# Max-plus stage: one of GpSimd's four tiles of f gets its rows by accumulating DMA, and GpSimd's region grows to 1840 tokens

## The diff under test

A_WIDE goes from 976 to 960 and V_WIDE from 992 to 976, so that GW, the rest of the 16384 tokens, goes from 1600 to 1840. GpSimd's fourth tile of f (LAST) has its first row added by GpSimd as before; for every later d the row is added by a DMA that reads x of this d from DRAM, one row for all partitions, and accumulates into the running value in SBUF. The DMA for d is issued when the maximum of d - 1 is done, and GpSimd waits for it after the three adds of the other tiles for d. All maxima stay on GpSimd. The rows for the other three tiles are loaded as before.

```diff
--- before.py
+++ after.py
@@ -32,7 +32,7 @@
 SEL = PARTS * UNIT
 ROWS = SEL + PARTS
 BIG = 3.4028234663852886e38
-A_WIDE, V_WIDE = 976, 992
+A_WIDE, V_WIDE = 960, 976
 
 
 def steps(eng, n, body):
@@ -810,6 +810,7 @@
         a_summed, a_relued, v_summed, v_maxed = sem("t_a_summed"), sem("t_a_relued"), sem("t_v_summed"), sem("t_v_maxed")
         a_out, v_out = [sem("t_a_out0"), sem("t_a_out1")], [sem("t_v_out0"), sem("t_v_out1")]
         grow_in = [sem("t_grow_in0"), sem("t_grow_in1")]
+        g_added, g_added_maxed, g_moved_first = sem("t_g_added"), sem("t_g_added_maxed"), sem("t_g_first")
         g_moved, g_maxed, g_out = sem("t_g_moved"), sem("t_g_maxed"), [sem(f"t_g_out{f}") for f in range(GF)]
         room_clear = sem("t_room_clear")
 
@@ -947,35 +948,66 @@
 
                 load_rows(0)
                 load_rows(1)
+
+
+                MOVED = GF - 1
+                LAST = MOVED
                 for half in range(2):
-                    moves, maxes = half * GF * D, half * GF * (D - 1)
+                    moves, maxes = half * (MOVED * D + 1), half * MOVED * (D - 1)
+                    added, added_maxed = half * (D - 1) * 16, half * (D - 2)
+
+                    def column(f, d):
+                        return s.wt[:, half * GF + f, d:d + 1]
+
                     for d in range(D):
                         n = (half * D + d) // GR
                         if d % GR == 0:
                             pool.wait_ge(grow_in[n % 2], n // 2 * 16 + 16)
-
-                        for f in range(GF):
-                            k = d * GF + f
+                        src = grow[:, n % 2, d % GR]
+                        if d == 0:
+                            if half:
+                                pool.wait_ge(g_out[LAST], 16)
+                            pool.tensor_tensor(grun[:, LAST], column(LAST, 0).to_broadcast([P, GW]), src, ALU.add)\
+                                .then_inc(g_moved, 1)
+                        else:
+
+                            if d > 1:
+                                pool.wait_ge(g_added_maxed, added_maxed + d - 1)
+                            else:
+                                pool.wait_ge(g_moved, moves + 1)
+                                pool.tensor_scalar(grun[:, LAST], grun[:, LAST], BIG, column(LAST, 1), ALU.min, ALU.max)\
+                                    .then_inc(g_moved_first, 1)
+                                pool.wait_ge(g_moved_first, half + 1)
+                            pool.dma_start(grun[:, LAST], s.dx_d[d, NA * AW:NA * AW + GW].partition_broadcast(P),
+                                           accum_op=ALU.add).then_inc(g_added, 16)
+
+                        for f in range(MOVED):
+                            k = d * MOVED + f
                             if d > 0:
-                                pool.wait_ge(g_maxed, maxes + (k - GF + 1))
+                                pool.wait_ge(g_maxed, maxes + (k - MOVED + 1))
                             elif half:
                                 pool.wait_ge(g_out[f], 16)
                             if k >= 2:
-                                pool.wait_ge(g_moved, moves + (k - 1))
-                            src = grow[:, n % 2, d % GR]
-                            old = grun[:, f] if d else s.wt[:, half * GF + f, 0:1].to_broadcast([P, GW])
+                                pool.wait_ge(g_moved, moves + 1 + (k - 1))
+                            old = grun[:, f] if d else column(f, 0).to_broadcast([P, GW])
                             pool.tensor_tensor(grun[:, f], old, src, ALU.add).then_inc(g_moved, 1)
-                            if 2 <= k < (D - 1) * GF + 2:
-                                e, g = (k - 2) // GF, (k - 2) % GF
-                                pool.tensor_scalar(grun[:, g], grun[:, g], BIG,
-                                                   s.wt[:, half * GF + g, e + 1:e + 2], ALU.min, ALU.max)\
+                            if f == MOVED - 1 and 0 < d < D - 1:
+                                pool.wait_ge(g_added, added + d * 16)
+                                pool.tensor_scalar(grun[:, LAST], grun[:, LAST], BIG, column(LAST, d + 1),
+                                                   ALU.min, ALU.max).then_inc(g_added_maxed, 1)
+                            if 2 <= k < (D - 1) * MOVED + 2:
+                                e, g = (k - 2) // MOVED, (k - 2) % MOVED
+                                pool.tensor_scalar(grun[:, g], grun[:, g], BIG, column(g, e + 1), ALU.min, ALU.max)\
                                     .then_inc(g_maxed, 1)
                         if d % GR == GR - 1 and n + 2 < NL:
-                            pool.wait_ge(g_moved, moves + (d * GF + GF))
+                            pool.wait_ge(g_moved, moves + 1 + (d * MOVED + MOVED))
                             load_rows(n + 2)
                     for f in range(GF):
                         f0 = (half * GF + f) * P
-                        pool.wait_ge(g_moved, moves + ((D - 1) * GF + f + 1))
+                        if f == LAST:
+                            pool.wait_ge(g_added, added + (D - 1) * 16)
+                        else:
+                            pool.wait_ge(g_moved, moves + 1 + ((D - 1) * MOVED + f + 1))
                         pool.dma_start(s.t_d[f0:f0 + P, NA * AW + A_WIDE:NA * AW + A_WIDE + GW], grun[:, f])\
                             .then_inc(g_out[f], 16)
                 for f in range(GF):
```

## The program it belongs to

```python
# xf: [16384, 256] (layer-normalised x), Wt: [1024, 256]
t = jnp.max(xx[:, None, :] + Wt[None, :, :], axis=-1) + bt
z = t[:, :, None]
cvx = jnp.max(z * sl_cvx[None] + of_cvx[None], axis=-1)
ccv = jnp.min(z * sl_ccv[None] + of_ccv[None], axis=-1)
return s * cvx + (1.0 - s) * ccv
...
classical = jax.nn.gelu(xf @ Wc + bc, approximate=False)
g = jax.nn.sigmoid(xf @ Wg + bg)
fused = g * trop + (1.0 - g) * classical
out = fused @ Wd + bd
```

## Baseline

| | |
|---|---|
| median of 3 runs | 14793.03 us (14786.18 to 14797.0) |
| profiled execution | 14784.11 us, span 14781.7 us |
| busy share of the span | PE 72%, DVE 95%, ACT 92%, POOL 75% |
| VectorE's passes of the max-plus stage (line 1084) start | 1530.0 to 12362.6 us |
| GpSimd's last add of the stage ends, stores issued | 12140 us |
| GpSimd's instruction that loads rows (line 945) | 0.77 us, every 41.6 us (two d) |
| VectorE's 128x512 operation (line 570) | 750 ns |
| mean HBM traffic over the span | 217 GB/s |

### One profiled run, no edit

One profiled execution on the slowest core, in us unless ns is written; L12 is line 12 of the kernel. 1 busy time (PEld: TensorE's weight loads), 2 busy tenths in 40 slices (PEclk: granted clock), 3 DMA queues, 4 the chain that ended last, 5 costly groups with the idle time before them and its releaser, 6 DMA issues. The chain is left out here.

```text
span 14781.7 us, 234897 instructions
## 1 busy us (share of the span) xinstructions
PE 10611.1 (72%) x53340; PEld 3983.8 (27%) x53340; DVE 14068.9 (95%) x12935; ACT 13556.3 (92%) x15112; POOL 11115.4 (75%) x4680
## 2 busy tenths in 40 slices
PE   8995566666666666666666666666666666999998
PEld 5664111111111111111111111111111112444454
DVE  6774999999999999999999999999999998999998
ACT  3444899999999999999999999999999998999997
POOL 2333999999999999999999999999999980000000
PEclk9996999999999999999999999999999999999999
DMA  1116787888888888888887888888788874111111
GB/s 58 45 45 222 257 276 272 276 272 275 274 270 272 272 274 275 273 275 279 272 275 273 278 270 272 270 275 275 270 275 272 276 268 140 46 54 47 54 49 42
DMA packets 1058791, 3220.76 MB, mean 218 GB/s; under 512 B 116248, under 2 KB 342304, under 8 KB 1055654
## 3 DMA queue, kind: packets, MB, share of 16 engines
q1 hardware_dynamic: 987180, 2784.16, 56.9%
q0 software_dynamic: 70784, 426.00, 7.8%
HBM read 3045.97 MB, written 163.79 MB: 217 GB/s over the span
## 5 line engine op out<-in xcount | busy, mean ns | idle before, releaser
L1051 ACT ACTIVATE t_achain<-t_achain 128x976 f32<-128x976 f32 x12240 | 10736.2, 1254 | 169.0 <-PE t_achain L999 168.9
L1084 DVE SCALAR_TENSOR_TENSOR t_vchain<-t_row,cut,t_vchain 128x992 f32<-128x992 f32 x9144 | 10680.0, 1250 | 103.5 <-PE t_vchain L999 58.5
L999 PE MATMUL t_achain<-t_ax,t_awt 64*128 64x464 bf16 (+1 forms) x24576 | 4778.0, 379 | 3576.3 <-ACT t_achain L1051 3133.7
L967 POOL TENSOR_TENSOR t_grun<-t_grun,t_grow 128x1600 f32<-128x1600 f32 x2040 | 7268.4, 3563 | 6.8
L999 PE MATMUL t_vchain<-t_vx,t_vwt 64*128 64x512 bf16 (+1 forms) x18432 | 3623.5, 375 | 113.3 <-DVE t_vchain L1084 79.4
L999 PEld LDWEIGHTS t_achain<-t_ax,t_awt 64*128 64x128 bf16 x24576 | 1178.7, 93 | 7872.7 <-ACT t_achain L1051 7703.6
L970 POOL TENSOR_SCALAR t_grun<-t_grun,wt 128x1600 f32<-128x1600 f32 x2040 | 3239.2, 1588 | 0.1
L999 PEld LDWEIGHTS t_vchain<-t_vx,t_vwt 64*128 64x128 bf16 x18432 | 909.1, 93 | 1059.3 <-DVE t_vchain L1084 1009.1
L1271 PE MATMUL f_chain<-f_t,f_diag 128*128 128x512 f32 x1536 | 803.1, 649 | 219.1 <-ACT f_chain L1386 186.0
L1373 ACT ACTIVATE f_piece<-f_t,f_rel,coef 128x1024 f32<-128x1024 f32 x768 | 919.2, 1229 | 0.2 <-DVE f_ccv L1488 0.2
L345 POOL TENSOR_TENSOR g_sqa<-g_sq 128x512 f32<-128x512 f32 x32 | 40.6, 1268 | 670.1 <-ACT g_sq L475 670.1
(11 more groups left out here) (129 smaller groups left out, 6713.9 us busy)
## 6 DMA issues: line engine op xcount, KB each, us to landing
t_row<-dx_scratch SPq DMA_DIRECT2D x4608, 496.0 KB, 5.7
t_grow<-dx_scratch POOLq DMA_DIRECT2D x256, 1600.0 KB, 10.8
f_t<-t_scratch SPq DMA_DIRECT2D x128, 512.0 KB, 3.6
t_scratch<-t_vout SPq DMA_DIRECT2D x74, 496.0 KB, 5.1
t_vx<-dxs_scratch SPq DMA_DIRECT2D x591, 48.0 KB
t_vx<-dxs_scratch SPq DMA_DIRECT2D x591, 45.0 KB
dxs_scratch<-n_part SPq DMA_DIRECT2D x96, 256.0 KB, 3.8
t_scratch<-t_aout SPq DMA_DIRECT2D x50, 488.0 KB, 4.6
```

The costliest lines, as they stand in the source:

```text
L967: pool.tensor_tensor(grun[:, f], old, src, ALU.add).then_inc(g_moved, 1)
L999: mm = pe.matmul(chain[:, lo:hi], weights[p0:p0 + HALF], x[p0:p0 + HALF, 0:hi - lo], start=first, stop=True, skip_group_check=True)
L1051: act.activation(achain[g][:, 0:AW], achain[g][:, 0:AW], ACT.Relu).then_inc(a_relued, 1)
L1084: ins = dve.scalar_tensor_tensor(chain, row[:, r], cut, chain, ALU.max, ALU.max)
```

## Measured

Change in run time: +7.7%.

The changed kernel took 15926.81 us (median of 4 runs, 15921.93 to 15942.69), the kernel before 14789.6 us (median of 4): the ratio is 1.0771, with a 95% interval of 1.0756 to 1.0786. It is 1137 us slower.

What follows compares the result with a forecast made beforehand. It took the max-plus stage as bound by three engines kept level, ScalarE, VectorE and GpSimd. From the kernel before (14789.6 us), 145 us off for narrower passes and 30 us added for traffic and stall gave 14680 us, range 14630 to 15350.

Steps and rivals of the forecast that it cites:

- The gain of the narrower passes: Max-plus stage: 16 fewer tokens in every ScalarE and VectorE pass, 1.6%, take 145 us off the end.
- GpSimd's own count: GpSimd's three adds, four maxima, row loading and issuing the accumulation take 20.6 us per d; the stage allows 21.0.
- a small stall: GpSimd waits one or two us in two d, as every second accumulation queues behind a row load.
- the price of traffic: DMA traffic in the max-plus stage rises from 273 to about 320 GB/s; with GpSimd's small stall this adds 30 us.
- The way it named for a slower kernel: Accumulations cost DMA engines twice, share passes 1, GpSimd stalls 6 us in two d, about 15300 us; slower had 0.40.

## Looking back

### Why the prediction was wrong

**The gain of the narrower passes was right.** The prediction took 145 us off for 16 tokens fewer in each pass of ScalarE and VectorE. The changed kernel without the fourth tile's DMAs took 155 us less than the kernel before.

**GpSimd's own count was right.** It was 20.0 us for each d without the issue of the accumulation, and 20.6 us with it, plus a small stall. The kernel without the accumulation needs 19.9 us a d (1469.6 to about 11665 us in 512 steps), and the changed kernel 21.07 us (1470 to 12256 us). The accumulation landed in 13.8 us (median), within the 16 us that GpSimd gave it, and GpSimd waited 152 us for it in all, 0.6 us in two d, where one or two had been expected. At this pace GpSimd ends some 50 us after VectorE's last pass of the kernel without the accumulation (12208 us), so on GpSimd's side the loss was as small as foreseen. The timeline of GpSimd in the changed kernel shows one step of d (start, us, instruction):

```profile
6012.69 0.92 POOL L981 DMA_DIRECT2D t_grun<-dx_scratch  x1
6013.28 4.44 POOL L993 TENSOR_TENSOR t_grun<-t_grun,t_grow 128x1840 f32<-128x1840 f32 x1
6017.35 2.15 POOL L1000 TENSOR_SCALAR t_grun<-t_grun,wt 128x1840 f32<-128x1840 f32 x1
6019.58 4.08 POOL L993 TENSOR_TENSOR t_grun<-t_grun,t_grow 128x1840 f32<-128x1840 f32 x1
6023.63 1.80 POOL L1000 TENSOR_SCALAR t_grun<-t_grun,wt 128x1840 f32<-128x1840 f32 x1
6025.52 4.08 POOL L993 TENSOR_TENSOR t_grun<-t_grun,t_grow 128x1840 f32<-128x1840 f32 x1
6030.53 1.80 POOL L996 TENSOR_SCALAR t_grun<-t_grun,wt 128x1840 f32<-128x1840 f32 x1 [0.93 <-DMA t_grun<-dx_scratch]
```

The accumulation is issued at 6012.69, and the maximum that needs it starts at 6030.53 with a wait of only 0.93 us.

**The step that failed** was the price of traffic: "Traffic rises from 273 to about 320 GB/s, and 345 was reached at a full share", and 30 us for that and the small stall. It counted gigabytes, where the time of the DMA engines was the limit. The engines were 81% taken before. An accumulating transfer takes 1.86 times the engines' time of a plain one of the same bytes (2342 against 1260 us for 480 MB), and in a stage of about 10.7 ms that is 22% of the engines on top of the 84% measured with no such transfers: 1.06, more than there is. Even the plain bytes cost more than the term: copied and not added, they brought the traffic to 317 GB/s, near the 320 that was forecast, and the kernel took 334 us more than with no such transfers. With the addition the term of 30 us measured 1294 us.

**The way it named for a slower kernel had the right cause and the wrong victim.** It said that an accumulation may cost twice a plain transfer and that the share would pass 1, and from that it let GpSimd stall and end last, at about 15300 us. GpSimd was hardly held up. The loads of the other queue, the t_row rows of VectorE, took the shortage: they landed in 13.6 us in place of 5.7, and VectorE waited 1197 us for them. The range ended at 15350 us because that victim was priced, and not this one.

**The main cause of the measured outcome** is therefore this: the accumulating DMAs fill the 16 DMA engines, and VectorE, which needs a fresh row from DRAM for every two passes, starves. With the addition dropped and the same bytes copied the kernel took 14967.57 us, with no such transfers 14633.11 us; 959 of the 1294 us between that and 15926.81 us are the price of accumulating and 334 us that of the bytes. That HBM ran out is excluded: with the addend read from SBUF, which spares HBM 480 MB, the time was 15904.59 us. The same number of accumulations over half the tokens took 14929.63 us, so it isn't a price for each of them either: a packet of 3680 bytes took 296 ns accumulating, one of 7360 bytes 567 ns, where a plain one of 7360 bytes took 279 ns.

The Trainium skill, "Collectives: The Full Stack", section "The bandwidth ceiling: the fold count and why AG ≠ RS ≠ AR", says of reduce-scatter in a ring of cores, whose addition is done by the DMA engines, that it is slower than all-gather for its two source reads and not for the addition, and gives a measured ratio of 1.93. That is another kind of transfer, but the 1.86 measured here agrees in size; that it is the second read, of the destination, that costs the time fits the runs but was not separated by one.

The granted clock of TensorE, which fell from 0.99 to 0.84 in the stretch from 4000 to 8000 us, does not look like a second cause of any size: by the releasers that the profile names, VectorE waited 143 us for TensorE where it waited 58.5 us before, so about 85 us stand against it. No run held the clock fixed. It was at 0.99 again once VectorE was no longer starved.

**What stays open.** Why the shortage falls on one queue. With no extra transfers and a share of 0.84 the t_row loads land in 6.3 us, with plain ones and 0.91 in 10.6 us, and accumulating at 0.94 in 13.6 us, while GpSimd's own row loads (t_grow) move only from 11.4 to 12.2 us. The Trainium skill, "DMA: Bandwidth & Descriptors", section "SWDGE vs HWDGE vs iDMA", says that each DMA engine takes the queues of the two kinds in turn. GpSimd's queue took 0.336 of the engines in the changed kernel, less than half, so it would be served in full and the rest be short; the landing times agree, but this is argued and not shown, as no run here varied the queues. Nor was it tried whether deeper buffers of rows would win back a part. At 0.91, with plain transfers, VectorE already waits 363 us, so a mean share under 1 does not mean that every load is in time. Where the room is shortest shows in the trace. VectorE's rows are loaded in groups of eight, and the first of each group is issued about 4 us after its buffer is free, as SyncE issues other loads ahead of it: in that kernel 363 of 430 us of gaps before a pass with a new row fell on that first row, and with the accumulations 549 of 1308 us. No run issued that row earlier, and why some issues of SyncE took longer in a full DMA is open too.

### What to carry to other kernels

Before work is moved from a compute engine to the DMA, add up the DMA engines' time and not the gigabytes: the share of the stage, plus the new bytes at the price that this kind of transfer has, and count an accumulating one about twice. Even plain bytes began to cost here between a share of 0.84 and 0.91. And ask whose loads have the least time to spare, those issued late above all: here the full DMA held up the queue that feeds the bottleneck engine, and hardly the queue that brought the load.

### What was not expected of the hardware

- An accumulating DMA from DRAM into SBUF, 128 rows of 7360 bytes, took 1.86 times the engines' time of a copy (2342 against 1260 us for 480 MB), and the same, within 2%, with the addend in SBUF (2306 us). By the packet it was 567 ns against 279 ns for 7360 bytes (medians).
- While VectorE starved, the mean share of the 16 engines over 4000 us was 0.94 and not 1, with 296 GB/s moved; with the same bytes copied and not added it was 0.91 with 317 GB/s.
- GpSimd's issue of the accumulation took about 0.88 us where that of the same copy took 0.58 us (medians), and with half the bytes still 0.88 us.
